# Order of loads, stores and products in the projection stage of an attention and expert block

**Profiler page.** One profiled execution on the slowest core, in us unless ns is written; L12 is line 12 of the kernel. 1 busy time (PEld: TensorE's weight loads), 2 busy tenths in 40 slices (PEclk: granted clock), 3 DMA queues, 4 the chain that ended last, 5 costly groups with the idle time before them and its releaser, 6 DMA issues. The chain is left out here.

```text
span 1195.9 us, 34261 instructions
## 1 busy us (share of the span) xinstructions
PE 1081.7 (90%) x13030; PEld 871.8 (73%) x13030; DVE 492.9 (41%) x1283; ACT 434.5 (36%) x975; POOL 487.0 (41%) x745
## 2 busy tenths in 40 slices
PE   4668789999999999989999999999999999999990
PEld 3445467776777776656776776899999999999990
DVE  2435377777777775464222222222222222222220
ACT  2426577777777775211111111222222222222210
POOL 2001145445545543005666400055555555455542
PEclk9879799999999999999999999999999999999995
DMA  4333423333333333111233322688888888788854
GB/s 110 119 126 119 120 86 113 114 118 122 111 116 119 117 114 101 45 33 35 64 84 94 95 67 73 196 218 225 215 226 215 227 221 227 211 227 219 224 120 132
DMA packets 111142, 164.95 MB, mean 138 GB/s; under 512 B 14792, under 2 KB 84280, under 8 KB 110792
## 3 DMA queue, kind: packets, MB, share of 16 engines
q1 hardware_dynamic: 90664, 142.42, 38.2%
q0 software_dynamic: 19056, 20.14, 10.4%
q10 hardware_dynamic: 1264, 0.22, 0.1%
HBM read 130.87 MB, written 35.34 MB: 139 GB/s over the span
## 5 line engine op out<-in xcount | busy, mean ns | idle before, releaser
L610 POOL DMA_INDIRECT acc_dram<-ys,lists x87 | 137.6, 1581 | 258.4 <-DVE ys L1045 106.2
L686 ACT ACTIVATE probs<-ps,nmax 128x212 f32<-128x212 f32 x432 | 165.2, 433 | 89.6 <-DVE nmax L831 86.7
L1038 DVE TENSOR_TENSOR m_h<-m_sg,ps 128x512 f32<-128x512 f32 x87 | 59.9, 688 | 287.6 <-ACT m_sg L729 287.6
L1343 PE MATMUL ps<-xa,w13r 128*128 128x128 f32 x1392 | 169.8, 276 | 0.3 <-ACT xa L723 0.3
L1343 PEld LDWEIGHTS ps<-xa,w13r 128*128 128x128 f32 x1392 | 162.3, 192 | 0.5 <-issue 0.5
L831 DVE TENSOR_REDUCE nmax<-ps 128x1 f32<-128x212 f32 x324 | 126.4, 446 | 56.2 <-PE ps L1154 56.1
L1248 PE MATMUL ps<-c_x,sw13a_sb 64*128 64x384 f32 x768 | 145.1, 488 | 4.5 <-DVE s_h L993 4.5
L1359 PE MATMUL ps<-w_sb,m_h 128*128 x696 | 136.4, 339 | 0.0
L716 ACT ACTIVATE s_sg<-ps 128x384 f32<-128x384 f32 x96 | 47.1, 490 | 237.1 <-PE ps L1248 232.6
L729 ACT ACTIVATE m_sg<-ps 128x512 f32<-128x512 f32 x87 | 51.9, 597 | 219.1 <-PE ps L1348 216.6
L1167 PE MATMUL ps<-ident_sb,probs 128*98 128x128 f32 x864 | 117.8, 280 | 12.8 <-ACT probsT L693 11.4
(11 more groups left out here) (133 smaller groups left out, 1312.8 us busy)
## 6 DMA issues: line engine op xcount, KB each, us to landing
w13r<-in_w13a SPq DMA_DIRECT2D x87, 512.0 KB
w13r<-in_w13b SPq DMA_DIRECT2D x87, 256.0 KB
vst<-v_dram SPq DMA_DIRECT2D x144, 147.0 KB
v_dram<-a_v SPq DMA_DIRECT2D x12, 576.0 KB, 3.4
w_sb<-in_w SPq DMA_DIRECT2D x8, 768.0 KB
xn_dram<-xn SPq DMA_DIRECT2D x36, 128.0 KB
a_x<-in_x SPq DMA_DIRECT2D x12, 288.0 KB, 4.0
x_p<-in_x SPq DMA_DIRECT2D x36, 96.0 KB
```

The costliest lines, as they stand in the source:

```text
L610: nc.gpsimd.indirect_dma_start(acc_dram, bass.IndirectOffsetOnAxis(ap=lists[:, j, 0:1], axis=0), ys[:, j % V8, :], None, compute_op=ALU.ad ...
L686: nc.scalar.activation(probs[:, batch % 2, r, :], ps[:, r, 0:NKEY], ACT.Exp, bias=nmax[:, batch % 2, r:r + 1]).then_inc(b_exp, 1)
L1343: mm(ps[:, g + k, 128 * f:128 * (f + 1)], w13r[:, j % RING, k, 128 * f:128 * (f + 1)], xa[:, j % 2, 0:128], start=f == 0, stop=False, skip ...
```

**Old kernel.**

- median of 3 runs: 1195.71 us (1194.1 to 1198.97)
- the profiled execution's own time: 1197.66 us
- its span in the profile: 1195.9 us
- TensorE busy: 1081.7 us, 90% of the span
- TensorE's mean granted clock: 0.972 of full speed
- projection stage: first product of band 0: 18.05 us
- projection stage: tails of band 0, of band 11: 24.23 us, 126.66 us
- first scores of the attention stage: 133.02 us

**Reference program.**

```
xn  = layernorm(x)                       # per token, over the 192 numbers
qkv = xn @ qkv_w.T + qkv_b               # the projections: q, k, v for 12 heads
reg_k, reg_v = registers @ qkv_w[192:].T + qkv_b[192:]
scores = q @ [k, reg_k].T / 4, masked to the 7 x 7 window
x   = x + softmax(scores) @ [v, reg_v] @ out_w.T + out_b
t   = t + moe(layernorm(t))              # experts w1, w3, w2 and shared sw1, sw3, sw2
```

**Patch.**

- `a_x` becomes a ring of three bands; `load_band(n)` waits from band 3 on, until band n-3 has been normalised.
- SP's stream is rearranged. The identity comes before the load of band 1. The loads of bands 2, 3 and 4 stand among the constants (behind `bv_sb`, behind `iotas_sb`, behind the masks), and `store_v(0)` stands before the 12 pieces of `wo_sb`. The register values (L410 before, L381 after) stand behind the zeros. Then each turn is `load_band(n)`, `store_v(n - 4)` for n from 5 on, with `tile_in(n - 8)` in turns 8 to 10.
- DVE runs `normalize(0)`, `stats(1)` and `normalize(1)` before `scales()`, which waits for constants that ACT loads.
- ACT makes its first copy before it waits for the biases and the scales.
- PE runs `group_main(n, 2)` behind `transpose_x(n + 1)` and no longer before the value products.

```diff
-        a_x = place("a_x", [128, 2, 3, D], f32, at)
+        a_x = place("a_x", [128, 3, 3, D], f32, at)
...
             def load_band(n):
-                if n >= 2:
-                    sp.wait_ge(a_norm, n - 1)
-                sp.dma_start(a_x[:, n % 2, :, :], x[n * BAND:(n + 1) * BAND, :].rearrange(
-                    "(s p) d -> p s d", p=128)).then_inc(a_xld[n % 2], 16)
+                if n >= 3:
+                    sp.wait_ge(a_norm, n - 2)
+                sp.dma_start(a_x[:, n % 3, :, :], x[n * BAND:(n + 1) * BAND, :].rearrange(
+                    "(s p) d -> p s d", p=128)).then_inc(a_xld[n % 3], 16)
...
-            for n in range(2, NB):
+            for n in range(5, NB):
                 load_band(n)
-                if n == 2:
-                    sp.wait_ge(r_v, 1)
-                    for c in range(3):
-                        for p in range(2):
-                            sp.dma_start(vst[7 * WC:7 * WC + NREG, c, p, 1, :], reg_v[:, :]).then_inc(r_vin, 16)
-                store_v(n - 2)
-                if 4 <= n < 7:
-                    tile_in(n - 4)
-            store_v(NB - 2)
-            store_v(NB - 1)
+                store_v(n - 4)
+                if n >= 8 and n - 8 < 3:
+                    tile_in(n - 8)
+            for n in range(NB - 4, NB):
+                store_v(n)
...
             xnT_out(0)
+            act.wait_ge(s_bias, 16 * BIASES)
+            act.wait_ge(s_bq, 1)
...
             stats(0)
-            scales()
             normalize(0)
             stats(1)
             normalize(1)
+            scales()
...
-                if n:
-                    pe.wait_ge(a_qev, 2 * n)
-                group_main(n, 2)
...
                 if n + 1 < NB:
                     transpose_x(n + 1)
+                if n:
+                    pe.wait_ge(a_qev, 2 * n)
+                group_main(n, 2)
```

More of the change, by code:

```diff
@@ L209, in metaformer_block @@
         s_bq = sem("s_bq")
-        a_xld = sems("a_xld", 2)
+        a_xld = sems("a_xld", 3)
         a_var = sem("a_var")
@@ L328, in load_band @@
             def load_band(n):
-                if n >= 2:
-                    sp.wait_ge(a_norm, n - 1)
-                sp.dma_start(a_x[:, n % 2, :, :], x[n * BAND:(n + 1) * BAND, :].rearrange(
-                    "(s p) d -> p s d", p=128)).then_inc(a_xld[n % 2], 16)
+                if n >= 3:
+                    sp.wait_ge(a_norm, n - 2)
+                sp.dma_start(a_x[:, n % 3, :, :], x[n * BAND:(n + 1) * BAND, :].rearrange(
+                    "(s p) d -> p s d", p=128)).then_inc(a_xld[n % 3], 16)
             load_band(0)
+            sp.dma_start(ident_sb[:], ident).then_inc(s_ident, 16)
             load_band(1)
-            sp.dma_start(ident_sb[:], ident).then_inc(s_ident, 16)
             for rows, at0 in ((wqk[:, 0, :, :], 0), (wqk[0:32, 1, :, :], 96)):
@@ L346, in _, with store_v @@
             sp.dma_start(bv_sb[:], bv).then_inc(s_w, 16)
+            load_band(2)
+            def store_v(n):
+                sp.wait_ge(a_vev, 3 * n + 3)
+                sp.dma_start(v_dram[PADT + n * BAND:PADT + (n + 1) * BAND, :].rearrange("(s p) d -> p s d", p=128),
+                             a_v[:, n % 2, :, :]).then_inc(a_vst[n % 2], 16)
             for dst, src in ((bo_sb, bo), (gate_sb, gate_t), (tri_sb, tri.bitcast(bf16)), (ids_sb, token_ids),
@@ L350, in _ @@
                 sp.dma_start(dst[:], src).then_inc(s_attn, 16)
+            load_band(3)
             for r in range(4):
@@ L355, in _ @@
                                  mask_k[:, i * 3 * NMASK:(i + 1) * 3 * NMASK].bitcast(bf16)).then_inc(s_attn, 16)
+            load_band(4)
+            store_v(0)
             sp.wait_ge(s_wo, 1)
@@ L368, in _ @@
             sp.dma_start(acc_dram[T:T + 128, :], zeros[:, 0:D]).then_inc(s_pad, 16)
[L370 to L373, removed]
+            sp.wait_ge(r_v, 1)
+            for c in range(3):
+                for p in range(2):
+                    sp.dma_start(vst[7 * WC:7 * WC + NREG, c, p, 1, :], reg_v[:, :]).then_inc(r_vin, 16)
             def tile_in(m):
@@ L637, in _ @@
             act.dma_start(iotae_sb[:], iota_e).then_inc(s_bias, 16)
-            act.wait_ge(s_bias, 16 * BIASES)
-            act.wait_ge(s_bq, 1)
             def xnT_out(n):
@@ L765, in stats @@
             def stats(n):
-                dve.wait_ge(a_xld[n % 2], 16 * (n // 2) + 16)
+                dve.wait_ge(a_xld[n % 3], 16 * (n // 3) + 16)
                 for s in range(3):
-                    ins = nc.vector.bn_stats(a_st[:, s, :], a_x[:, n % 2, s, :])
+                    ins = nc.vector.bn_stats(a_st[:, s, :], a_x[:, n % 3, s, :])
                 step(ins)
@@ L781, in normalize @@
                     for lo, hi, at0 in ((0, D, 0), (128, D, D)):
-                        ins = nc.vector.tensor_scalar(a_xn[:, n % 2, s, at0:at0 + hi - lo], a_x[:, n % 2, s, lo:hi],
+                        ins = nc.vector.tensor_scalar(a_xn[:, n % 2, s, at0:at0 + hi - lo], a_x[:, n % 3, s, lo:hi],
                                                       a_mv[:, s, 0:1], a_rs[:, s:s + 1], ALU.subtract, ALU.mult)
```

**Outcome.** Run time went down by 3.4%.

The changed kernel takes 1157.91 us (median of 4 runs, 1153.28 to 1158.76), the kernel before 1197.34 us in the runs beside it (median of 4, 1194.1 to 1202.98). The ratio is 0.966, with a 95% interval of 0.961 to 0.970: faster by 3.4%. Forecast were 1158 us and a range of 1153 to 1168.

A forecast was written before the change was run, and what follows sets the result against it. TensorE in the projection stage was held by waits for loads of x, the clock they cost and group 2's wait. Tails of band 11: 21.4 + 11 x 6.2 - 0.65 = 88.95, gain 37.7, so 1158 us; range 1153 to 1168.

The forecast's parts named there:

- the head: Start of the projection stage: register products 2.85 us earlier, at 11.5, held by bv_sb; tails of band 0 at 21.4 us.
- The turn: TensorE from tails to tails without load waits: 6.2 us, where a short turn before took 7.11.
- the two bounds: Limits for the turn: 6.05 us with no surplus anywhere, 6.39 if only the wait of 0.72 us goes.
- the surplus: Main products of a turn: 0.1 us by which the third group exceeds the price taken from value products.
- the moved product: Main product of group 2, at 5.45 us in the turn; ACT ends last_heads at 4.58, so no wait.
- the 0.45 us for `q_out`: TensorE's wait before the first main product of each turn; stays, since q_out needs the first tail done.
- the second rival: ACT's copy and last_heads still end the chain: turn stays 7.11 us, band 11 tails at 98.96, 1168 us; chance 0.08.
- nothing is lost: Band 5's load: VectorE 1.1 us late for its statistics, but TensorE has 1.4 us to spare.
- the bound of 4 us: Most that band 5's load may cost, if stores of 576 KB and loads going out together slow each other.
- The rival of a clock that stays low: TensorE's clock at its lower level: turns 11.5 us, stage ends 20 us later than before, 1216 us; chance 0.02.
- The tiles: Windows loaded by tile_in in turns 8 to 10: by the mean, 5 us of transfer work fits a 6.2 us turn.
- the backlog: If few engines carry windows: 2.8 us a turn, 8.4 after three, beside some 10 us of slack; no loss.

The follow-up runs named there:

- the order undone: Changed kernel with TensorE's main product of group 2 before the value products again: 1167.69 us, ratio 0.976 to the kernel before.
- the ring alone: Kernel before with a ring of three bands for x and nothing else: 1192.51 us against 1190.43, ratio 1.0015.
- the early load: Changed kernel with the load of band 5 right behind the first store of values, ahead of output weights and zeros: 1155.09 us, ratio 0.966.
- Two experiments: Changed kernel with a ring of two bands for x: 1161.28 us; changed kernel with the keys' main product before that of group 0: 1162.6 us.
- the keys first: Changed kernel with the main product of the keys (group 1) before that of group 0 in each turn: 1162.6 us, ratio 0.973.
- the queue spread with the keys first: Changed kernel with constants cut into three pieces between loads and stores, and the keys' main product first in each turn: 1147.65 us, ratio 0.963.
- both edits: Changed kernel with the keys' main product first in each turn and band 5's load right behind the first store: 1152.53 us, ratio 0.967.
- the queue spread: Changed kernel with constants cut into three pieces, loads of bands 5 to 7 and stores placed between, then store before load: 1152.12 us, ratio 0.969.

**Why the prediction was right.**

**The whole stage.** The gain up to the tails of band 11 is 38.63 us, forecast were 37.7. It is right in its mechanism and close in its sum, but the sum has errors of both signs: the head gave 1.04 us more, the eleven turns 11 x 0.14 = 1.5 us more, the turn of band 3 1.6 us less. That the whole time came out within 0.1 us of the forecast is luck: the same kernel had medians of 1153.93 and 1154.24 us in the two later comparisons, where the kernel before had 1194.55 and 1190.43. The forecast gives a ratio of 1158 / 1195.71 = 0.968, and the three comparisons gave 0.965 to 0.970.

**The head.** Forecast 2.85 us, measured 3.89. TensorE's timeline of the changed kernel:

```profile
11.11 0.61 PE L1090 MATMUL ps<-reg_m,w_m 128*128 128x16 f32 x2 [0.79 <-DMA bv_sb<-in_bv]
...
14.76 2.93 PE L1073 MATMUL ps<-a_xnT,w_m 128*128 128x384 f32 x4
...
19.60 0.81 PE L1073 MATMUL ps<-a_xnT,w_m 128*128 128x384 f32 x2
```

The register products did wait for `bv_sb` as said, but it landed at 11.1 and not 11.5, since SP had got to it by 8.75. In the two other profiles of the changed kernel SP got to it at 9.37 and 9.38, as before the change, and the register products start at 11.55 and 11.59, as summed. The rest is band 0, from its first product to its tails: 20.34 - 14.76 = 5.58 us instead of 6.18, where the prediction kept it. The order of products is not shown to be the reason: this stretch took 4.76 to 6.04 us in the eleven profiles that have the new order, and 6.18, 5.90 and 4.89 (the kernel before, the order undone, the ring alone) in the three that have the old. What varies is the moment from which the records are short; here four main records take 2.93 us and the last two 0.81. The granted clock reads 1.00 through all of this, from 8 to 22 us, so only the durations show it, and what sets the moment was not tested. So the head varies by over 1 us between executions, and the 1.04 us above the forecast are no more than that.

**The turn.** 6.2 forecast, 6.06 measured, near the lower of the two bounds (the prediction has 6.05 for it; its own terms without the surplus, 2.33 + 1.3 + 0.98 + 0.74 + 0.65, give 6.0): the transposes, followed by a main product, take 0.66 instead of 0.74, and the surplus of 0.1 us on the main products is only 0.05. That the moved product doesn't wait, and that the 0.45 us for `q_out` stays, came as said, and with the order undone all turns were 7.11, the price of the second rival: 98.70 against 98.96.

**The loads.** The place was right and the term was not: "nothing is lost" at band 5, measured 1.58 us. The load was expected 15.15 us behind the tails of band 0 and went out at 37.03 - 20.34 = 16.7: the twelve pieces of the output weights took 6.11 us of SP instead of 5.43, the zeros 1.74 instead of 0.95. And turns of 6.06 instead of 6.2 wanted it 0.4 us earlier. So the statistics were late by 2.2 us and not by 1.1, which is more than the 1.4 us that TensorE had to spare; and behind the keys it also waited 0.44 us for the normalisation, which the prediction left out. All this is inside the bound of 4 us that was given. What the prediction did not see is the store of band 1, equally late behind the same constants; only the early load brought it out.

**The clock.** The rival of a clock that stays low was wrong for the change, whose granted clock is 1.00 through all eleven turns, also that with 0.65 us of wait. Two experiments show what a lower clock costs in one turn: behind 4.05 and 3.5 us of idle in one piece the products of the turn took 1.7 and 2.8 us more than in an undisturbed one, and the turn came to about 12 us with the wait.

**The tiles.** No wait in the changed kernel in the turns with windows, as summed; one appeared when turns were 5.6 us and the store stood behind a set of windows. A load of x behind windows took up to 7.2 us to land where the longest before was 5.3, which fits the backlog. That seven engines carry the windows rests on the share of 0.44 and on the rule that the prediction cites from the Trainium skill; no run took the windows apart, so it is argued and not shown.

**The end.** The change's whole gain of 40.2 us of span is 1.6 us more than that of the stage. It can't be put down to the change: from the last tails to the end of the span the same code took 1061.5 to 1075.9 us in the profiles of this study, and 1067.1, 1067.7 and 1062.6 in the changed kernel's own three. The three longest are the load of band 5 early (1074.9), the keys first (1075.9) and the queue spread with the keys first (1073.6). In the same three TensorE waits longest for the gathered tokens of the experts: 2.7, 4.2 and 2.5 us, against 0 to 0.2 in the changed kernel's (waits of TensorE in the last stage, the keys first):

```profile
PE ps L1333 <- DMA xg<-xn_dram,lists: 4.2, 7, 1.2
```

That accounts for a part of it; why it varies was not tested. It is the reason to read the experiments from the eleven turns.

**What to carry to other kernels.**

A load that needs only a free buffer should not stand in a queue behind a store that waits for this turn's result; give it its own place first, and count buffers afterwards. Here the third buffer alone gave nothing, and taken out of the changed kernel it cost 4.4 us at one place. The queue's new order was not run by itself; what is left for it, as an estimate, is the 38.6 us of the stage less the head (3.9), the order of products (10.0) and the third buffer (4.4), some 20 us. Where two chains are of the same length, as in the short turns of the kernel before, shortening one alone is worth nothing and the second is worth its full price, so price an edit against the chain beside it. Constants that are wanted late belong in pieces between the transfers that are wanted soon, and whoever shortens the turns must look again at what is tied to the queue and not to the turns.

**What was not expected of the hardware.**

A wait of TensorE of 0.65 us and one of 0.44 us in the same turn left the granted clock at 1.00, and so did waits of 1.62 and 0.82 us with both edits. One of 4.05 us in one piece brought it to a mean of 0.52 over the 3 us from 47 us on, and six records of values took 2.13 us instead of 1.14. So 3.4 us more of lateness of one load cost 4.4 us. One of 3.5 us, with a mean of 0.72 over its turn, came from an edit that made every undisturbed turn faster.

SP's issue of the same twelve transfers took 5.43 us in the kernel before, 6.11 in the changed one and 6.68 with the queue spread, where a store and a load had gone out just ahead of them. That is up to 0.1 us a transfer; what makes them slower was not tested.
